# A graph network layer pair: steps moved off VectorE in the second sweep, and two column passes over the whole last row block

## What was changed

In sweep 2 the aggregates of row blocks 0 and 7 become copies on ScalarE (block 7 goes on in its PSUM bank, and is no longer saved in `part` and added). The separate addition of epsilon to the variance goes: the square root takes epsilon as its bias, and the correction step adds it. The inverse degree is written to its place without a copy, and the last `add_bm` is moved into sweep 1. Lags and PSUM banks of sweep 2 are new. The last row block's two column passes go over all eight units. At the start the first two units come in halves, and the first `x` blocks whole.

```diff
-AH2 = {0: 0, 1: 1, 2: 2, 3: 0, 7: 1, 5: 1, 6: 0, 4: 2}
+AH2 = {0: 0, 1: 1, 2: 2, 3: 0, 7: 3, 5: 1, 6: 0, 4: 2}
-STEP_NAMES = ("aggregate", "out", "relu", "add", "stats", "moments", "value", "sqrt", "recip", "square", "fix", "rstd",
-              "shift", "norm")
+STEP_NAMES = ("aggregate", "out", "relu", "add", "stats", "moments", "sqrt", "recip", "square", "fix", "rstd", "shift",
+              "norm")
 LAGS = [
-    (3, 2, 8, 9, 10, 11, 12, 14, 15, 15, 16, 18, 19, 21),
-    (4, 3, 9, 10, 11, 12, 13, 15, 15, 16, 18, 18, 19, 21),
-    (4, 3, 8, 8, 9, 10, 11, 13, 14, 15, 18, 19, 19, 23),
-    (4, 4, 8, 9, 10, 11, 14, 16, 17, 18, 19, 22, 22, 24),
-    (4, 4, 9, 11, 12, 13, 14, 15, 15, 16, 17, 18, 19, 21),
-    (4, 4, 8, 12, 13, 13, 16, 18, 19, 21, 21, 21, 22, 24),
-    (4, 4, 9, 11, 13, 15, 15, 16, 17, 17, 20, 20, 23, 23),
+    (7, 2, 11, 11, 12, 13, 14, 14, 15, 16, 18, 19, 20),
+    (7, 2, 11, 12, 12, 13, 14, 14, 14, 18, 20, 22, 24),
+    (7, 2, 11, 12, 13, 14, 15, 15, 16, 17, 19, 20, 21),
+    (7, 2, 11, 12, 13, 14, 15, 15, 16, 17, 18, 19, 20),
+    (7, 2, 10, 12, 13, 14, 15, 15, 16, 17, 18, 18, 19),
+    (5, 2, 8, 9, 10, 11, 12, 12, 13, 14, 15, 16, 17),
+    (4, 2, 8, 9, 10, 11, 12, 12, 13, 14, 15, 16, 17),
...
-TAIL = 4
+TAIL = 8
 TAIL_NAMES = ("aggregate", "relu", "add", "stats", "sqrt", "root", "norm")
 TAIL_LAGS = [
-    (6, 9, 13, 14, 13, 15, 16),
-    (13, 13, 15, 20, 21, 22, 22),
+    (4, 6, 10, 16, 18, 19, 22),
+    (10, 9, 17, 20, 23, 24, 24),
 ]
-TAIL_OUT = 3
+TAIL_OUT = 5
...
+WHOLE = (0, NB - 1)
...
-ROWACC_LAG = {k: min(4, 1 + k // 4) if k < UPB else max(0, 4 - (k - UPB) // 2) for k in range(N1)}
+TURN0_LAG = (1, 1, 2, 3, 3, 3, 3, 3, 3, 3, 3, 3, 4, 4, 4, 4)
+ROWACC_LAG = {k: TURN0_LAG[k] if k < UPB else max(0, 4 - (k - UPB) // 2) for k in range(N1)}
...
+FIRST = 2
...
-        ah2_bank = [sum_bank[0][0], ah_bank, sum_bank[1][0]]
+        ah2_bank = [sum_bank[0][0], sum_bank[1][0], mlp_bank[0], ah_bank]
...
-                sp.dma_start(slot(n), adj[source]).then_inc(s_raw[n % RAW_SLOTS], 16)
+                if n < FIRST:
+                    for h in range(2):
+                        c = slice(h * BLOCK, (h + 1) * BLOCK)
+                        sp.dma_start(slot(n)[:, c], adj[source][:, c]).then_inc(s_a0[n][h], 16)
+                else:
+                    sp.dma_start(slot(n), adj[source]).then_inc(s_raw[n % RAW_SLOTS], 16)
...
-            act.dma_start(piece(res, 0, 0), x1[0][:, :HALF]).then_inc(s_x0[0][0], 16)
-            act.dma_start(piece(part, 0, 0), x2[0][:, :HALF]).then_inc(s_x0[1][0], 16)
+            act.dma_start(cols(res, 0), x1[0]).then_inc(s_x0[0], 16)
+            act.dma_start(cols(part, 0), x2[0]).then_inc(s_x0[1], 16)
...
+            def deviation(q, moments, count):
+                act.wait_ge(moments, count)
+                nc.scalar.activation(root[q][:, JT:2 * JT], meanvar[q][:, 1:2 * JT:2], ACT.Sqrt,
+                                     bias=eps_all[:, :]).then_inc(s_sqrt[q], 1)
+
+            def copy_aggregate(p, i):
+                act.wait_ge(s_used, NA + LAST[p] + 1)
+                if p >= 2:
+                    act.wait_ge(s_z, p - 1)
+                nc.scalar.activation(hid[p % 2][:, :], ah2_bank[AH2[i]][:, :], ACT.Copy).then_inc(s_copied, 1)
...
-            def square(r, call, q=0):
-                dve.wait_ge(s_root[q], call * ROOT_STEPS + 2)
-                nc.vector.tensor_tensor(fix[q], r, r, ALU.mult).then_inc(s_root[q], 1)
+            def square(r, call, q=0, first=0):
+                dve.wait_ge(s_root[q], root_count(call, q) + first + 1)
+                nc.vector.scalar_tensor_tensor(out=fix[q], in0=r, scalar=-0.5, in1=r,
...
+            def times_variance(call, q=0):
+                dve.wait_ge(s_root[q], root_count(call, q) + 2)
+                nc.vector.scalar_tensor_tensor(out=fix[q], in0=meanvar[q][:, 1:2 * JT:2], scalar=LN_EPS, in1=fix[q],
+                                               op0=ALU.add, op1=ALU.mult).then_inc(s_root[q], 1)
...
-            def variance(s, base, q=0):
-                dve.wait_ge(s, base + 3)
-                nc.vector.tensor_scalar(value[q], meanvar[q][:, 1:2 * JT:2], LN_EPS, None, ALU.add)\
-                  .then_inc(s_root[q], 1)
...
-                if i == 0:
-                    nc.vector.tensor_copy(hid[p % 2][:, :], ah2_bank[AH2[i]][:, :]).then_inc(s_agg, 1)
-                else:
-                    dve.wait_ge(s_part, i)
-                    nc.vector.tensor_tensor(hid[p % 2][:, :], ah2_bank[AH2[i]][:, :], cols(part, i),
-                                            ALU.add).then_inc(s_agg, 1)
+                dve.wait_ge(s_part, i)
+                nc.vector.tensor_tensor(hid[p % 2][:, :], ah2_bank[AH2[i]][:, :], cols(part, i), ALU.add)\
+                  .then_inc(s_agg, 1)
...
```

More of the change, by code:

```diff
@@ L81 @@
 assert all(STEP_AT[p]["norm"] <= STEP_AT[p + 1]["norm"] for p in range(NB - 2))
+assert all(STEP_AT[p]["recip"] <= STEP_AT[p + 2]["moments"] for p in range(NB - 3))
+WHOLE = (0, NB - 1)
+ADDED = [i for i in ROWS2 if i not in WHOLE]
+COPIED = [i for i in ROWS2 if i in WHOLE]
 N7 = (NB - 1) * UPB
@@ L128 @@
 LAST_ACT = {"sums": 5, "relu0": 9, "degree_sqrt": 9, "relu1": 10, "relu2": 10, "sqrt": 14}
-LAST_DVE = {"bm": 8, "degree_value": 9, "degree": 10, "add": 11, "stats": 12, "moments": 13, "invert": 14, "newton": 15,
-            "norm": 16, "high": 17, "low": 18}
+LAST_DVE = {"degree_value": 9, "degree": 9, "add": 12, "stats": 12, "moments": 13,
+            "invert": 14, "newton": 15, "norm": 16, "high": 17, "low": 18}
 W_LAYER = [[(3 * br + l) * D for l in range(LAYERS)] for br in range(2)]
@@ L150 @@
 LN2_STEPS = 4
-TAIL_STEPS = 9
-ROOT_STEPS = 4
+TAIL_STEPS = 8
 HALF = BLOCK // 2
@@ L192, in build @@
         root = [sb(f"root{q}", [P, 3 * JT]) for q in range(2)]
-        dcur = sb("dcur", [P, JT])
+        eps_all = sb("eps_all", [P, 1])
         tail_stats = wts[:, 0:JT * 6]
         tail_meanvar = wts[:, JT * 6:JT * 8]
-        tail_root = wts[:, JT * 8:JT * 12]
-        tail_value, tail_sroot, tail_fix, tail_rstd = [[tail_root[:, o + 2 * half:o + 2 * half + 2] for half in range(2)]
-                                                       for o in range(0, 4 * JT, JT)]
+        tail_root = wts[:, JT * 8:JT * 11]
+        tail_sroot, tail_fix, tail_rstd = [[tail_root[:, o + 2 * half:o + 2 * half + 2] for half in range(2)]
+                                           for o in range(0, 3 * JT, JT)]
+        tail_var = [tail_meanvar[:, half * JT + 1:(half + 1) * JT:2] for half in range(2)]
         rowsum = [part[:, 0:BLOCK] if g == 0 else rowacc[:, 0:BLOCK] for g in range(NB)]
@@ L215, in build @@
         mix_bank = bank("mix")
-        ah2_bank = [sum_bank[0][0], ah_bank, sum_bank[1][0]]
+        ah2_bank = [sum_bank[0][0], sum_bank[1][0], mlp_bank[0], ah_bank]
         z_bank = [sum_bank[0][1], sum_bank[1][1]]
-        s_x0 = [[sem(f"x{br}_first_loaded{h}") for h in range(2)] for br in range(2)]
-        s_a0 = [sem(f"raw_first_loaded{h}") for h in range(2)]
+        s_x0 = [sem(f"x{br}_first_loaded") for br in range(2)]
+        s_a0 = [[sem(f"raw{n}_first_loaded{h}") for h in range(2)] for n in range(FIRST)]
         s_x = [sem(f"x_loaded{k}") for k in range(NB)]
@@ L245, in build @@
         s_agg = sem("agg_ready")
+        s_copied = sem("agg_copied")
         s_z = sem("z_done")
@@ L263, in end_root, with root_count, aggregated @@
             return (2 * NB, 0)[p % 2] + p // 2, p % 2
+        def root_count(call, q=0):
+            if q == 1:
+                return 3 * call
+            turns = min(call, 2 * NB)
+            return turns // 2 * 7 + turns % 2 * 4 + 3 * (call - turns)
+        def aggregated(i):
+            return (s_copied, COPIED.index(i) + 1) if i in WHOLE else (s_agg, ADDED.index(i) + 1)
         def slot(n):
@@ L282, in loads @@
         def loads(n):
-            return 16 * (n // RAW_SLOTS + (n % RAW_SLOTS > 0))
+            return 16 * (n // RAW_SLOTS + (n % RAW_SLOTS >= FIRST))
         def split_count(n):
-            return n + 2
+            return n + 1 + FIRST
         def acc_count(k):
@@ L314, in load_x @@
                 sp.dma_start(cols(part, k), x2[k]).then_inc(s_x[k], 16)
[L316 to L320, removed]
             for n, (kind, k) in enumerate(STREAM):
-                if n == 0:
-                    continue
                 if kind == "turn":
@@ L352, in _ @@
             pool.memset(hid[0][:, :], 0.0).then_inc(s_ones, 1)
+            pool.memset(eps_all[:, :], LN_EPS).then_inc(s_ones, 1)
             pool.wait_ge(s_deg, 1)
@@ L367, in _, with high_first @@
         def _(act):
-            act.dma_start(piece(res, 0, 0), x1[0][:, :HALF]).then_inc(s_x0[0][0], 16)
-            act.dma_start(piece(part, 0, 0), x2[0][:, :HALF]).then_inc(s_x0[1][0], 16)
+            act.dma_start(cols(res, 0), x1[0]).then_inc(s_x0[0], 16)
+            act.dma_start(cols(part, 0), x2[0]).then_inc(s_x0[1], 16)
             def x_high_first(br, h):
```

(143 more changed lines are left out.)

5 lines of the change are left out of this document (removed), and 2 rows, old and new, of the table LAGS.

## What the kernel has to compute

```python
def branch(x, a, eps, W, b):
    ax = a @ x
    h = ax + (1.0 + eps[0]) * ax
    for i in range(3):
        h = relu(h @ W[i].T + b[i])
    return h
x = layernorm(x + concat(branch(x, adj, eps1, W1, b1), branch(x2, adj, eps2, W2, b2)) @ Wm.T + bm)
dinv = sum(adj, axis=1) ** -0.5
x = layernorm(x + relu((dinv[:, None] * adj * dinv[None, :]) @ x @ W))
```

## Where the time went without the edit

| | before |
|---|---|
| time of the profiled execution / its span | 603.75 / 602.0 us |
| PE busy, span | 589.5 us (98%) |
| VectorE (DVE) busy | 507.5 us (84%) |
| ScalarE (ACT) busy | 297.4 us (49%) |
| PE busy 0 to 40 us / 580 to 592 / 592 to 602 | 36.55 / 11.52 / 1.42 us |
| DVE busy 500 to 510 / 530 to 540 / 550 to 560 / 570 to 580 | 4.96 / 9.30 / 10.00 / 9.97 us |
| DMA share, same stretches | 0.50 / 1.03 / 1.00 / 0.99 |

### Its profile

How to read it: one execution, slowest core, us unless ns; L and a number is a source line. 1 busy time by engine, 2 the same in 40 slices (tenths; PEclk the granted TensorE clock), 3 DMA queues, 4 the chain that set the end, 5 groups by cost and what they waited for, 6 DMA issues and landing times.

```text
span 602.0 us, 7453 instructions
## 1 busy us (share of the span) xinstructions
PE 589.5 (98%) x2710; PEld 486.0 (81%) x2710; DVE 507.5 (84%) x825; ACT 297.4 (49%) x402; POOL 10.9 (2%) x21
## 2 busy tenths in 40 slices
PE   8999999999999999999999999999999999999994
PEld 4787788888888888888888888888888877888893
DVE  5999999989898969896968696787587965999997
ACT  6644543643363255324532363225454255778885
POOL 0000040000000000000000000000000000000001
PEclk9999999999999999999999999999999999999997
DMA  8966863544455435532542353334474555899962
GB/s 302 342 237 220 268 213 105 193 157 141 140 175 172 134 106 182 160 120 88 192 141 87 124 175 114 129 109 136 142 244 163 188 183 201 287 398 348 331 227 88
DMA packets 32996, 112.29 MB, mean 187 GB/s; under 512 B 3968, under 2 KB 4864, under 8 KB 32960
## 3 DMA queue, kind: packets, MB, share of 16 engines
q1 hardware_dynamic: 32112, 109.73, 53.7%
q0 software_dynamic: 560, 1.84, 0.8%
q10 hardware_dynamic: 288, 0.26, 0.2%
HBM read 109.71 MB, written 2.10 MB: 186 GB/s over the span
## 4 chain that ended last, share of the span: by engine, by line
PE 81%; DVE 11%; issue 3%; DMA 2%; SPq 1%; ACT 1%; DVEq 0%
PE sum L905 20%; PE sum L906 20%; PE sum L907 20%; PE ah L905 4%; PE ah L907 4%; PE ah L906 4%; DVE x_lo L551 4%; PE mix L945 2%; DVE a_lo L551 2%; PE mlp L936 2%; PE mlp L927 1%; PE mlp L926 1%; PE mlp L929 1%; DMA part<-x 1%; DMA raw<-adj 1%
## 5 line engine op out<-in xcount | busy, mean ns | idle before, releaser
L391 ACT ACTIVATE a_hi<-raw 128x1024 fp32r<-128x1024 f32 x155 | 163.3, 1061 | 204.9 <-PE ah L907 135.1
L551 DVE TENSOR_TENSOR a_lo<-raw,a_hi 128x1024 fp32r<-128x1024 f32 x155 | 188.8, 1222 | 58.8 <-ACT a_hi L391 58.1
L905 PE MATMUL sum<-a_hi,x_hi 128*128 128x512 f32 x512 | 202.1, 395 | 2.1 <-DVE a_lo L551 2.0
L907 PE MATMUL sum<-a_hi,x_lo 128*128 128x512 f32 x512 | 199.3, 389 | 0.0
L906 PE MATMUL sum<-a_lo,x_hi 128*128 128x512 f32 x512 | 199.3, 389 | 0.0
L568 DVE TENSOR_TENSOR rowacc<-rowacc,raw 128x1024 f32<-128x1024 f32 x120 | 146.4, 1220 | 0.1
L905 PEld LDWEIGHTS sum<-a_hi,x_hi 128*128 128x128 f32 x512 | 96.2, 188 | 24.6 <-issue 4.4
L907 PEld LDWEIGHTS sum<-a_hi,x_lo 128*128 128x128 f32 x512 | 96.1, 188 | 20.2
L906 PEld LDWEIGHTS sum<-a_lo,x_hi 128*128 128x128 f32 x512 | 96.2, 188 | 19.9 <-issue 0.7
L551 DVE TENSOR_TENSOR x_lo<-raw,x_hi 128x1024 fp32r<-128x1024 f32 x44 | 52.4, 1216 | 5.2 <-ACT x_hi L391 5.2
L391 ACT ACTIVATE x_hi<-raw 128x1024 fp32r<-128x1024 f32 x44 | 44.8, 1056 | 12.1 <-PE ah L907 6.7
(11 more groups left out here) (121 smaller groups left out, 562.5 us busy)
## 6 DMA issues: line engine op xcount, KB each, us to landing
raw<-adj SPq DMA_DIRECT2D x199, 512.0 KB, 3.4
res<-x SPq DMA_DIRECT2D x7, 256.0 KB, 5.6
part<-x SPq DMA_DIRECT2D x7, 256.0 KB, 7.3
out<-res POOLq DMA_DIRECT2D x7, 256.0 KB, 2.3
wts<-weights SPq DMA_DIRECT2D x1, 576.0 KB, 5.0
raw<-adj SPq DMA_DIRECT2D x2, 256.0 KB, 3.5
out<-res SPq DMA_DIRECT2D x2, 128.0 KB, 1.7
res<-x ACTq DMA_DIRECT2D x1, 128.0 KB, 3.4
```

The lines of the kernel that those rows point to most:

```text
L391: nc.scalar.activation(hi[:, c], slot(n), ACT.Copy).then_inc(s_hi, 1)
L551: nc.vector.tensor_tensor(lo[:, c], slot(n), hi[:, c].bitcast(F32), ALU.subtract).then_inc(s_lo, 1)
L905: nc.tensor.matmul(acc[:, :], w_hi[:, wc], hi[:, ac], start=first, stop=False)
L907: return nc.tensor.matmul(acc[:, :], w_lo[:, wc], hi[:, ac], start=False, stop=last)
```

## Forecast, written ahead of the run

TensorE was taken to set the pace from 40 to 587 us, leaving gains only at the start and the end: 603.96 - 1.4 (last low part sooner) - 0.8 (start) = 601.8 us, range 599.6 to 604.2.

## Timing with the edit

Change in run time: +0.58%.

The changed kernel took 607.81 us (median of 4 runs, 605.87 to 608.55) against 604.14 us: ratio 1.0058, 95% interval 1.0038 to 1.0079. It is slower by 3.7 us, where 601.8 us and a gain were forecast. VectorE has less to do (503.9 us busy, 507.5 before) and this bought nothing.

What follows compares the result with a forecast made beforehand.

Steps and rivals of the forecast that it cites:

- Left columns first does not shorten the stretch, TensorE will wait: End of sweep 2: TensorE wants the last low part some 3 us sooner, VectorE can't give it; the stretch stays about 14.4 us.
- the sum behind it: Last low part to end of span: 6.5 us matmuls, 0.7 first output product, 4.8 right half, 2.4 store; 14.4 us.
- the 4.8: Right half's aggregate to its last normalisation: about 4.8 us alone, the left half's statistics done in shadow, against 5.5 before.
- The last low part comes 1.4 us sooner: VectorE before the last low part: copy 1.4, aggregate 0.6, additions 0.4, wait 0.7 us removed, 1.7 added; net 1.4 us sooner.
- The 0.8 us at the start: Start: halving the second unit closes TensorE's 1.46 us gap; the DMA keeps later units late, so 0.8 us gain.
- The strongest way to a loss that it named: Loads hold VectorE back, row block 5's steps delay the last low part 1.7 us, no start gain: 605.7 us; slower 0.08.

## Review

### Why the prediction was wrong

It forecast 601.8 us, faster; the kernel took 607.81 us, slower by 3.7.

**The main cause is the pass order.** With the two column passes over all eight units, TensorE wants the last low part early, can't have it, and has eight right half-units, 8 x 6 x 0.12 = 5.8 us, still to do when it comes. With all output products moved later, so that TensorE had no wait between 50 and 580 us, the kernel with passes over eight units took 607.87 us, and the same kernel with passes over four 604.86; the kernel before, timed beside them, took 604.06. So with the products out of the way the pass order makes up 3.0 of the 3.8 us; the 0.8 that are left are not clear of noise (ratio 1.0010, interval 0.9999 to 1.0021). In both traces the last low part is ready 99.02 us behind a common mark, the start of the row sums of the last row block near 490 us; the end follows 15.0 us later in one and 13.1 in the other. Of the 3.0 us between the medians these traces show 1.9 there; the rest is not explained, as one execution of each kernel was traced.

**"Left columns first does not shorten the stretch, TensorE will wait" was right in kind, and the sum behind it was luck in part.** From the last low part to the end 14.4 us were forecast and 15.0 measured. The passes take 7.3 us of it up to the right aggregate, near the 7.2 in the sum (6.5 for 54 half-wide matmuls, and 0.7 for the output product, which the sum needs on top). The step that failed is the next one: the left half's statistics were to be finished in the shadow of the right pass, so that the right half runs alone in 4.8 us. They were not. The left half's output product stands in the right pass and runs at 593.90 us, so that its addition comes at 595.21 us and its normalisation at 599.55, 3.6 us behind the right aggregate (2.6 before: 596.69 against 594.12). From the right aggregate to the end of the last normalisation 5.4 us were measured; the 4.8 are met only up to its start, and with the left half's steps in between. (Two of its readings of the kernel before were off, without weight for the outcome: the last low part is ready at 587.56 us, not 587.4, and from the right aggregate to the end of the last normalisation are 5.7 us, not 5.5.) From the right aggregate to the end of the span are 7.7 us with passes over eight units and 7.6 over four (both with the products later). So the longer right pass hid nothing, and only put the right aggregate off: 7.3 us behind the last low part instead of 5.5.

**"The last low part comes 1.4 us sooner" was wrong: it came 1.1 us later.** The prediction added up VectorE's steps over the whole of sweep 2. VectorE was indeed early, by 3.7 us at the 53rd of the 64 units of sweep 2 (low part ready at 567.26 us instead of 571.00), and lost it over the last eleven, which took 4.8 us longer. Before, then after:

```profile
569.78 1.22 DVE L551 TENSOR_TENSOR x_lo<-raw,x_hi 128x1024 fp32r<-128x1024 f32 x1
```

```profile
566.07 1.19 DVE L585 TENSOR_TENSOR x_lo<-raw,x_hi 128x1024 fp32r<-128x1024 f32 x1
```

Only 0.57 us of the 4.8 are a wait. The rest is VectorE's own steps: between these low parts and the last ones it has 12 statistics instructions instead of 4, three additions instead of one and three aggregates instead of two. They are of three row blocks, not only of row block 5, whose four steps were put at 1.7 us: part of the lead was work put off. Nor is the sum of VectorE's steps the only limit. When row block 5's steps were moved behind the last low part alone, it came only 0.4 us sooner after the mark and the kernel took 607.93 us: VectorE then waited 1.40 us for ScalarE, whose order has a normalisation of 1.65 us ahead of the last two high parts, and the normalisation itself had waited 0.54 us for VectorE. The Trainium skill, "TensorE: Matmul & The Clock Gate", "Architectural detail", calls ScalarE and VectorE strict FIFO; this wait agrees.

**A wait that the prediction did not see.** The new lags put row block 1's aggregate 7 units behind its last unit on VectorE, but its output product 2 units behind on TensorE. VectorE was only four units ahead (its 38th low part was ready at 544.46 us, TensorE was through the 34th unit at 544.70), so TensorE waited 1.93 us, in a stretch where it had had no gap. In two of the four traces with that wait (2.00 and 2.22 us there) the granted clock then fell to about half, 1.2 GHz instead of 2.4, for some 3 us, and the stretch up to row block 7's product took 10.8 us; in the other two (1.93 and 1.67 us) it took 9.2. With the passes over four units, moving the products later took the kernel from 606.77 to 604.86 us; with the passes over eight it won nothing (607.55 and 607.87 us), since TensorE waits in the left pass anyway. So this is a second cause, and the two cover each other: against the kernel before beside it, the pass order without this wait loses 3.8 us, the wait without the pass order 2.6, both together 3.4, and neither 0.8.

**The 0.8 us at the start did not come.** The gap of 1.46 us ahead of the second unit closed, and TensorE began the fifth unit 1.5 us sooner (18.30 us instead of 19.80). But the first `x` blocks, now loaded whole, let TensorE start at 6.37 us instead of 5.92, and new waits of 0.41 and 0.51 us appear at the third and sixth unit. From there nearly all units are spaced 2.87 us, which is what VectorE needs for a low part, a part of `x` and a row sum; before, some units had no row sum among them. By the 13th unit TensorE was 0.12 us late (41.87 us instead of 41.75): VectorE's work was only put off. At the mark near 490 us the seven traces with the new start are 0.13 to 1.08 us later than the one of the kernel before, 0.58 on average.

**The strongest way to a loss that it named held in one half at most.** Loads would keep VectorE from running ahead, while row block 5's steps delay the last low part by 1.7 us: 605.7 us. The steps did delay it, by 0.4 us as far as a run shows; the loads did not keep VectorE from a lead of 3.7 us. It left out the wait and the clock, and the sum put the pass order at about nothing.

### What to carry to other kernels

When the last piece of work is split in two passes, the whole second pass stands behind whatever the first one waits for: look whether its inputs are ready early, and whether the first half's steps really end before the second half's begin. A lead in the middle of a schedule can be work put off: count the steps that are left, too. When lags are retuned, compare for every product the lag of the step that makes its input on one engine with the lag of its use on the other, less the lead that the trace shows between them. To weigh two delays in the same chain, take away both and then put back one at a time; taking away one of them alone can look as if it won nothing.

### What the runs showed that was not expected

A wait of 2.00 us in the middle of a TensorE stream was followed by a granted clock of 0.64 and 0.51 in the next two windows of 2 us, and cost 1.6 us on top; a wait of 1.93 us at the same place in another execution of the same kernel was not. Executions of the changed kernel differ by up to 4 us (606.05 to 610.05); such a fall of the clock can be 1.6 of them, and the rest is open. The Trainium skill, "TensorE: Matmul & The Clock Gate", "Part 1: The HAM clock gate", names two levels of the clock, 1.2 and 2.4 GHz, the lower one for an engine that has been idle; the 0.51 agrees with the lower level.

With row block 5's steps out of VectorE's way, a normalisation on ScalarE, which is busy for only 50% of the span, set when the last low parts came: it stood ahead of the high parts in the queue and waited for VectorE itself.
